# Attention and binarized FFN on one core: the first batch's x read as rows and turned by TensorE, the last batch's FFN by halves of its tokens

## What was changed

- x of batch 0 is read as rows, in two halves from two queues, straight into the tile that `weigh` reads anyway; TensorE transposes it into single PSUM banks, ScalarE rounds the high part, and VectorE instead of GpSimd takes the low part.
- Rows 4 to 7 of batch 0 are turned by TensorE as those of the last batch are; `carry(1, 0)` is gone.
- The rotary tables are stored once for q and k (256 KB each instead of 512 KB) and broadcast in `rotate`; they come from ScalarE's queue.
- Last batch: the FFN's up matmuls, gelu and split run for tokens 0 to 511 and then for 512 to 1023, in PSUM. The mean and variance of its two norms come from VectorE's `bn_aggr`; GpSimd keeps the power and the last product.
- The step lists of all five engines are new at the opening and in the last batches (only parts are shown).

```diff
@@ sync
+            sp.dma_start(xa[0][:, 0:TG, :], tokens_of(0)[:, 0:TG, :]).then_inc(s_x0_in[0], 16)
             sp.dma_start(w_raw[:, 0:D], wq[0]).then_inc(s_wqk_in, 16)
             sp.dma_start(w_raw[:, D:2 * D], wk[0]).then_inc(s_wqk_in, 16)
-            for n in (0, 1):
-                sp.dma_start(*stripe(0, n)).then_inc(s_xq_in, 16)
+            for n in range(NB):
+                sp.dma_start(*stripe(1, n)).then_inc(s_xq_in, 16)
...
-            sp.dma_start(cos_sb[:, :, :, :], cos_t).then_inc(s_table_in, 16)
-            sp.dma_start(sin_sb[:, :, :, :], sin_t).then_inc(s_table_in, 16)
...
-            stripes(1)
-            tokens(0)
+            tokens(1)
             stripes(2)
-            tokens(1)
             carry(0, 0)
             stripes(3)
-            carry(1, 0)
             carry(0, 1)
+            carry(1, 1)
@@ gpsimd
+            def second_rstd(h, c):
+                ts = slice(TG * h, TG * (h + 1))
+                before = LN2_STEPS * c + 5 * h
+                pool.wait_ge(s_ln2, before + 3)
+                pool.tensor_tensor(ln2[:, 7, ts], ln2[:, 5, ts], minus_half[:, ts], ALU.pow).then_inc(s_ln2, 1)
+                pool.wait_ge(s_ln2, before + 4)
+                pool.tensor_tensor(ln2[:, 6, ts], ln2[:, 4, ts], ln2[:, 7, ts], ALU.mult).then_inc(s_ln2, 1)
...
-            xT_low(0, 0)
-            xT_low(1, 0)
@@ tensor
+            def turn_x0(h):
+                pe.wait_ge(s_x0_in[h], 16)
+                dst = next_bank("x0T", h, 0)
+                for t in range(TG):
+                    ins = pe.transpose(dst[:, t * P:(t + 1) * P], xa[0][:, TG * h + t, :], ident[:, :])
+                ins.then_inc(s_xT[h], 1)
+            def up_half(h, q, c):
+                pe.wait_ge(s_x1T_lo[h], c + 1)
+                dst = next_pair("up_half", 2 * h + q, c)
+                for k in range(2):
+                    j = 2 * q + k
+                    pe.matmul(dst[:, half(k)], sgn1T[:, j, :], x1T_hi[:, half(h)], start=True, stop=False)
+                    ins = pe.matmul(dst[:, half(k)], sgn1T[:, j, :], x1T_lo[:, half(h)], start=False, stop=True)
+                ins.then_inc(s_up[2 * h + q], 1)
...
+                turn_x1(0, B - 1)
                 weigh(7, B - 1)
-                project_out(0, B - 1)
+                up_half(0, 0, B - 1)
+                up_half(0, 1, B - 1)
                 project_out(1, B - 1)
...
-                turn_x1(0, B - 1)
-                turn_x1(1, B - 1)
-                up(0, B - 1)
-                up(1, B - 1)
-                up(2, B - 1)
-                up(3, B - 1)
                 down(0, B - 2)
                 down(1, B - 2)
                 turn_y(0, B - 2)
                 turn_y(1, B - 2)
+                turn_x1(1, B - 1)
+                up_half(1, 0, B - 1)
+                up_half(1, 1, B - 1)
                 down_quarter(0, 0, B - 1)
...
@@ scalar
-            for n in (2, 3):
-                act.dma_start(xq[n * BLK:(n + 1) * BLK, :].rearrange("j (m i) -> j m i", i=BLK),
...
+            act.dma_start(xa[0][:, TG:NT, :], tokens_of(0)[:, TG:NT, :]).then_inc(s_x0_in[1], 16)
+            act.dma_start(cos_sb[:, :, :], cos_t).then_inc(s_table_in, 16)
+            act.dma_start(sin_sb[:, :, :], sin_t).then_inc(s_table_in, 16)
...
+            def gelu_half(h, j, c):
+                act.wait_ge(s_up[2 * h + j // 2], c + 1)
+                mine = pair_of["up_half", 2 * h + j // 2, c][:, half(j % 2)]
+                act.activation(mine, mine, ACT.Gelu, bias=b1_sb[:, j:j + 1], scale=alpha1[:, j:j + 1]
+                               ).then_inc(s_gelu[j], 1)
...
+            row_copy(4, 0)
...
+            y_half(0, B - 1)
             second_norm(0, B - 2)
             second_norm(1, B - 2)
             second_norm(2, B - 2)
-            y_half(0, B - 1)
@@ vector
+            def x0T_low(h):
+                dve.wait_ge(s_xT_hi[h], 1)
+                dve.tensor_tensor(xT_lo[:, half(h)], bank_of["x0T", h, 0][:, :], xT_hi[:, half(h)].bitcast(F32),
+                                  ALU.subtract).then_inc(s_xT_lo[h], 1)
+            def means(stat, ln, h, done, before):
+                ts = slice(TG * h, TG * (h + 1))
+                for t in tiles(h):
+                    ins = dve.bn_aggr(ln[:, 2:4, t], stat[:, t, :])
+                ins.then_inc(done, 1)
+                dve.wait_ge(done, before + 1)
+                dve.tensor_scalar(ln[:, 4, ts], ln[:, 2, ts], -1.0, None, ALU.mult).then_inc(done, 1)
+                dve.tensor_scalar(ln[:, 5, ts], ln[:, 3, ts], LN_EPS, None, ALU.add).then_inc(done, 1)
...
-            turn_row(4, 0)
...
-            turn_row(5, 0)
-            turn_row(6, 0)
-            turn_row(7, 0)
+            row_copy(4, 0)
...
```

More of the change, by code:

```diff
@@ L47, in attention_ffn_kernel @@
     LATE = GROUPS[1]
+    BY_PE = {rc: n + 1 for n, rc in enumerate((r, c) for c in (0, LAST) for r in LATE)}
     ctx = ExitStack()
@@ L129, in attention_ffn_kernel @@
         s_xq_in = sem("s_xq_in")
+        s_x0_in = [sem(f"s_x0_in{h}") for h in range(NG)]
         s_xa_in, s_stored = ([sem(f"{n}{i}") for i in range(2)] for n in ("s_xa_in", "s_stored"))
@@ L165, in tiles, with by_squares, carried, tokens_of @@
             return range(TG * h, TG * (h + 1))
+        def by_squares(r, c):
+            return sum((r, i) not in BY_PE for i in range(c + 1))
+        def carried(g, c):
+            return GROUP_IN * by_squares(GROUPS[g][-1], c)
         def live(c):
             return 0 <= c < B
+        def tokens_of(c):
+            return x[c].rearrange("(n p) d -> p n d", p=P)
         block = ctx.enter_context(nc.Block())
@@ L194, in stripes @@
             def stripes(c):
-                sp.wait_ge(s_xT[0], c)
-                sp.wait_ge(s_xT[1], c)
+                for h in range(NG):
+                    sp.wait_ge(s_xT[h], c)
                 for n in range(NB):
@@ L452, in wait_freed @@
                     pe.wait_ge(s_gelu[i], c + 1)
-                    if c == LAST and i > 0:
-                        pe.wait_ge(s_hid_lo[i], c + 1)
+                if task == "up_half":
+                    h, q = divmod(i, 2)
+                    for j in (2 * q, 2 * q + 1):
+                        pe.wait_ge(s_hid_lo[j], c + 1 + h)
                 if task == "rowT":
-                    pe.wait_ge(s_rowT_act[i], 1)
-                    pe.wait_ge(s_rowT_dve[i], 1)
+                    pe.wait_ge(s_rowT_act, BY_PE[i, c])
+                    pe.wait_ge(s_rowT_dve, BY_PE[i, c])
                 if task == "px":
@@ L483, in next_bank, with setup_turn_wv, setup_wvo @@
                 return bank_of[task]
+            def turn_x0(h):
[4 more added lines that the diff above has]
+                ins.then_inc(s_xT[h], 1)
+            def setup_turn_wv():
+                pe.wait_ge(s_wvo_in, 32)
+                pe.transpose(next_bank("wvo", 0, 0)[:, 0:P], wv_sb, ident[:, :]).then_inc(s_prep_pe, 1)
+            def setup_wvo():
+                pe.wait_ge(s_prep, 1)
+                pe.matmul(bank_of["wvo", 0, 0][:, P:P + D], wvT, wo_sb, start=True, stop=True).then_inc(s_prep_pe, 1)
             def setup_turn_sgn1():
@@ L519, in weigh @@
                 if r == 0:
[L520 to L523, removed]
+                    if c == 0:
+                        pe.wait_ge(s_x0_in[0], 16)
+                        pe.wait_ge(s_x0_in[1], 16)
+                    else:
+                        pe.wait_ge(s_xa_in[c % 2], 16 * ((c + 1) // 2))
+                if (r, c) in BY_PE:
+                    pe.wait_ge(s_rowT_act, BY_PE[r, c])
+                    pe.wait_ge(s_rowT_dve, BY_PE[r, c])
                 elif r == GROUPS[g][0]:
-                    pe.wait_ge(s_probT_in[g], GROUP_IN * (c + 1))
+                    pe.wait_ge(s_probT_in[g], carried(g, c))
                 if r % TG == 0:
@@ L895, in exponentials @@
                     act.wait_ge(s_rinv[r // TG], c)
-                if c == LAST and r - 3 in LATE:
-                    act.wait_ge(s_rowT[r - 3], 1)
-                elif r >= 3:
-                    act.wait_ge(s_turned[r - 3], c + 1)
-                elif c > 0:
-                    act.wait_ge(s_turned[(6, 7, 5)[r]], c)
+                if r >= 3 or c > 0:
+                    last = (r - 3, c) if r >= 3 else ((6, 7, 5)[r], c - 1)
+                    if last in BY_PE:
+                        act.wait_ge(s_rowT, BY_PE[last])
+                    else:
+                        act.wait_ge(s_turned[last[0]], by_squares(*last))
                 act.activation(prob[r % 3][:, 0:(r + 1) * P], pair_of["score", r, c][:, 0:(r + 1) * P], ACT.Exp,
@@ L908, in xT_high @@
                     act.wait_ge(s_qk[h], c)
-                act.activation(xT_hi[:, half(h)], xT[:, half(h)], ACT.Copy).then_inc(s_xT_hi[h], 1)
+                src = bank_of["x0T", h, 0][:, :] if c == 0 else xT[:, half(h)]
+                act.activation(xT_hi[:, half(h)], src, ACT.Copy).then_inc(s_xT_hi[h], 1)
             def tok_copy(h, c):
```

(127 more changed lines are left out.)

668 lines of the change are left out of this document (316 added, 352 removed).

## What the kernel has to compute

```python
q, k, v = x @ wq, x @ wk, x @ wv
q, k = fractional_rope(q) * DH**-0.5, fractional_rope(k) * DH**-0.5
p = softmax(q @ k.T - 1e30 * (i < j))
x = layernorm(x + (p @ v) @ wo)
h = gelu(x @ bw1.T + b1)          # bw = mean|w| of a row * sign(w)
x = layernorm(x + h @ bw2.T + b2)
```

## Baseline

| | before |
|---|---|
| time, median (three executions) | 306.39 us |
| the profiled execution: its own time / its span | 308.83 us / 307.0 us |
| busy TensorE matmul, weight load | 267.2 (87%), 234.6 (76%) us |
| busy VectorE, ScalarE, GpSimd | 230.6 (75%), 233.7 (76%), 175.8 (57%) us |
| mean granted TensorE clock | 0.962 of full speed |
| `turn_row` on VectorE (L1341), 60 instructions | 739 ns mean |
| `xT_low` on GpSimd (L307), 16 instructions | 1284 ns mean |
| DMAs that carry squares (L212) | 240 issues from the SyncE queue |

### Profiler output for the unedited kernel

The page is one execution under the profiler, slowest core; times in us unless marked ns, Lnnn a source line. Parts: engine busy times, 40 slices in busy tenths (PEclk is TensorE's granted clock), DMA queues, the critical chain, the costliest instruction groups (busy, mean ns, idle before and its releaser), DMA issues.

```text
span 307.0 us, 5699 instructions
## 1 busy us (share of the span) xinstructions
PE 267.2 (87%) x1797; PEld 234.6 (76%) x1797; DVE 230.6 (75%) x551; ACT 233.7 (76%) x385; POOL 175.8 (57%) x281
## 2 busy tenths in 40 slices
PE   0759779999998999999999999999999998959540
PEld 0649578887987898989898989898998897847320
DVE  2399999898988897799779977996696473550832
ACT  1246466555679979998899999887996996897852
POOL 1333424024366396639972884949279769796534
PEclk9969999999999999999999999999999999987985
DMA  9928286377539627652674157114932302002222
GB/s 154 226 64 147 61 135 153 80 111 163 155 74 176 158 52 112 150 136 50 108 166 126 46 138 173 24 46 123 268 83 66 88 2 72 0 0 68 63 71 74
DMA packets 62925, 31.97 MB, mean 104 GB/s; under 512 B 37808, under 2 KB 58800, under 8 KB 62896
## 3 DMA queue, kind: packets, MB, share of 16 engines
q1 hardware_dynamic: 60816, 31.35, 46.2%
q10 hardware_dynamic: 2080, 0.26, 0.6%
HBM read 10.23 MB, written 4.19 MB: 47 GB/s over the span
## 4 chain that ended last, share of the span: by engine, by line
PE 65%; SPq 12%; ACT 8%; DVE 4%; issue 4%; DMA 3%; POOL 2%; ACTq 0%; POOLq 0%; DVEq 0%
PE bank L530 17%; PE pair L510 12%; SPq L212 10%; PE bank L590 4%; PE pair L559 4%; PE bank L591 4%; PE pair L560 4%; PE bank L541 4%; DMA xq<-in_L_attn_x_dram 3%; PE bank L582 3%; ACT res L964 2%; PE pair L572 2%; PE bank L617 2%; PE bank L548 2%; PE pair L574 2%
## 5 line engine op out<-in xcount | busy, mean ns | idle before, releaser
L343 POOL TENSOR_TENSOR hid_lo<-hid,hid_hi 128x1024 fp32r<-128x1024 f32 x29 | 68.5, 2380 | 34.4 <-ACT hid_hi L949 34.4
L530 PE MATMUL bank<-probT,xa 128*128 128x128 f32 x576 | 68.6, 276 | 0.2 <-DMA probT<-turned 0.2
L530 PEld LDWEIGHTS bank<-probT,xa 128*128 128x128 f32 x576 | 66.4, 192 | 0.9 <-DMA probT<-turned 0.3
L902 ACT ACTIVATE prob<-pair,negmax 128x128 f32<-128x128 f32 (+3 forms) x64 | 47.3, 740 | 12.6 <-DVE negmax L1331 10.8
L1331 DVE TENSOR_REDUCE negmax<-pair 128x1 f32<-128x128 f32 (+3 forms) x64 | 47.2, 743 | 6.5 <-PE pair L513 6.3
L1341 DVE STREAM_TRANSPOSE turned<-prob 128x128 f32<-128x128 f32 (+7 forms) x60 | 43.0, 739 | 1.0 <-DMA probT<-turned 1.0
L510 PE MATMUL pair<-qkT_hi 128*128 128x512 f32 (+2 forms) x96 | 37.9, 395 | 3.3 <-ACT tok L916 2.0
L941 ACT ACTIVATE hid<-pair,b_sb,alpha 128x1024 f32<-128x1024 f32 x29 | 34.2, 1203 | 0.8 <-PE pair L560 0.6
L510 PE MATMUL pair<-qkT_hi,qkT_lo 128*128 128x512 f32 (+2 forms) x96 | 33.5, 349 | 0.0
L510 PE MATMUL pair<-qkT_lo,qkT_hi 128*128 128x512 f32 (+2 forms) x96 | 33.4, 348 | 0.0
L313 POOL TENSOR_TENSOR tok<-rot_cos,rot_sin 128x512 f32<-128x512 f32 x16 | 21.1, 1322 | 20.5 <-ACT tok L916 20.5
(11 more groups left out here) (97 smaller groups left out, 631.1 us busy)
## 6 DMA issues: line engine op xcount, KB each, us to landing
probT<-turned SPq DMA_DIRECT2D x112, 104.0 KB, 2.2
probT<-turned SPq DMA_DIRECT2D x128, 40.0 KB, 1.9
xa<-in_L_attn_x_dram SPq DMA_DIRECT2D x8, 512.0 KB, 4.5
xq<-in_L_attn_x_dram SPq DMA_DIRECT2D x30, 128.0 KB, 3.8
out_dram<-res SPq DMA_DIRECT2D x7, 512.0 KB, 3.5
cos_sb<-in_cos_dram SPq DMA_DIRECT2D x1, 512.0 KB, 4.5
sin_sb<-in_sin_dram SPq DMA_DIRECT2D x1, 512.0 KB, 6.0
hid<-in_L_ffn_w_dram SPq DMA_DIRECT2D x2, 256.0 KB, 5.2
```

Of the source, the lines that this page charges most:

```text
L343: pool.tensor_tensor(hid_lo[:, j, :], hid[:, j, :], hid_hi[:, j, :].bitcast(F32), ALU.subtract).then_inc(s_hid_lo[j], 1)
L530: ins = pe.matmul(bank_of["px", r // TG, c][:, me], xa[c % 2][:, j, :], probT[g][:, :, spot + j, :], start=j == 0, stop=j == r)
L902: act.activation(prob[r % 3][:, 0:(r + 1) * P], pair_of["score", r, c][:, 0:(r + 1) * P], ACT.Exp, bias=negmax[:, r:r + 1], accum_out=rows ...
```

## Forecast, written ahead of the run

TensorE was taken to bound the kernel, with 39.8 us idle to win; the opening worth about 3 + 2 - 3.8 = 1 us and the end 4, together 5, gave 301.0 us, range 295.0 to 307.0.

## Timing with the edit

The edit saved 4.3% of the run time.

The changed kernel takes 294.17 us (median of four executions, 292.43 to 294.66), the kernel before 306.78 beside it: ratio 0.957, 95% interval 0.9536 to 0.9603, 4.3% faster. On the chips of the experiments the kernel before took 308.2 to 308.3 us, so the kernels are compared by their ratios to it; one hundredth is 3.1 us. In two of the experiments (rows 4 to 7 by squares, and the filler) one execution of four was disturbed, at a lower clock and over 1.5% longer; it is in the median and not in the ratio.

A forecast was written before the change was run, and what follows sets the result against it.

The forecast's parts named there:

- What bounds the kernel: Whole kernel: TensorE bounds it, busy 267.2 of 307.0 us; its 39.8 us of idle time, at the two ends, are all to win.
- x as rows: Opening: x of batch 0 read as rows starts the first projection 3 us earlier, for 0.9 us of added TensorE transposes.
- Rows 4 to 7 on TensorE: Opening, batch 0: relieving VectorE wins 2 us of TensorE's idle time between 30 and 80 us; 26 transposes cost 2.9 us.
- The FFN by halves: Last batch: up matmuls of one half start before the other is normalised, filling idle time in 270 to 290 us: 3.5 us.
- The norm's means on VectorE: End, a last norm: GpSimd's seven small steps and power become VectorE's aggregate and the power, gaining 1 us.
- Half-size instructions on ScalarE: End: half-size instructions on ScalarE give back 0.5 us of the gain.
- The way to the other side: 3.8 us added TensorE work stays, TensorE awaits ScalarE's copies in the opening, last halves queue behind ScalarE's norms: 308 us; no separate chance.

## Review

### Why the prediction was wrong

The prediction was 301.0 us, with 295.0 to 307.0; the kernel takes 294.17. The main cause of the gain is in the last batches. With them alone changed the ratio to the kernel before is 0.9756, 7.5 us, where 4 were predicted; with the opening alone it is 0.9879, 3.7 us, where 1 was. Within the last batches it is two things together: the small steps of the norm factors taken from GpSimd, and the FFN by halves. The profiled executions are compared from a common point on: the same group of matmuls in the middle batches, where every kernel runs the same lists. Behind it the changed kernel is 9.0 us faster than before; it is 8.0 us slower with the small steps put back, 5.9 slower with the FFN whole, and 13.0 slower with both.

These are prices in the new order of the lists, and that order gains nothing by itself: with both parts undone and the lists kept it costs 3.9 us against the old lists, and the whole time is 1.0032 of before in spite of the new opening. So not all of the 8.0 us is a gain over the kernel before. About 4 of them (an estimate, from the 4.1 us that the hold-up alone cost in a run told below) are a loss that the new lists would bring in, VectorE's norms held up by GpSimd, and that the moved steps avoid; before, four such norms took 1.11 and 1.19 us, undisturbed.

- **What bounds the kernel.** The prediction said that TensorE's 39.8 us of idle time, at the two ends, are all there is to win. Right: idle time fell to 25.1 us, and its work hardly moved (267.2 to 265.5 us).
- **x as rows: first projection 3 us earlier, 0.9 us of transposes.** x itself came 3.0 us sooner (4.0 for 7.0 us), but the projection only 1.7 (9.85 to 8.11), because the key weight, landing at 6.4 us, became the last arrival, and VectorE splits it before it takes x's low part. With x by squares again the kernel was 2.6 us slower, about the 2.1 us that the two terms come to; that the size fits is in part luck, since the squares then landed 1.1 us later than in the kernel before.
- **Rows 4 to 7 on TensorE: 2 us of idle time won, 2.9 us of transposes paid.** This step failed in the opening. Put back on VectorE, the kernel was 4.8 us slower, though TensorE had fewer transposes to do: it waited 4.2 us for VectorE's weight set-up, 1.1 for its low part and 2.0 for the carried squares. VectorE was full from 30 to 40 us in the profile before, with TensorE at 7.1 of 10 there. The work taken off VectorE, with what stood behind it in its list, was the price, and not TensorE's transposes. The 4.8 us hold in the new order, where the weight set-up stands behind one of these rows; before, TensorE waited there 2.7 us for the low part and 0.4 for the set-up. Together with the 2.6 us for x they come to 7.4, more than the opening gained, so these prices do not add up to the gain, and the single tables and the new order of the opening were not tried by themselves. For the opening alone the profile shows 7.9 us less idle time (5 assumed) for 2.9 us more work (3.8 assumed): 5.0 us, where the prediction had 1.
- **The FFN by halves: 3.5 us.** The mechanism was right, the size too small: 5.9 us behind the common point. With the whole FFN all 16 up matmuls wait for the second half's norm, seven of them at the lower clock level (one every 0.43 us), and TensorE then waits 2.6 us for GpSimd's low part (2.7 in the kernel before), which the halves give to VectorE; the prediction did not count that.
- **The norm's means on VectorE: 1 us.** This term was mis-sized most: 8.0 us in the new lists, and some 4 (8.0 less the 4 us that the new lists bring in) against the kernel before. It priced only the last chain, from the last statistics to the last store, and for that it was about right: with the second norm alone back on GpSimd the kernel was 0.8 us slower by the ratios, which is not clear of the noise, and 2.15 behind the common point. The first norm has the same small steps, and in GpSimd's list they stand in front of three low parts of 2.38 us each. With them there, GpSimd runs back to back from 256.5 to 263.5 us, and VectorE's four norms of that half take 6.3 us instead of 1.1, though their factors are ready. A filler of 1.44 us on GpSimd for which nobody waits brought the same picture (5.98 us) and cost 3.8 us by the ratios, 4.1 behind the common point; TensorE waited 2.7 us for those norms. Of the 8.0 us about 4.1 are this exclusion and 2.15 the second norm. The remaining 1.7 were not isolated; the trace shows 0.8 us of them, in which the second half's norms waited for GpSimd's power.

  The Trainium skill, page "SBUF — State Buffer", section "Who interferes with whom", says that a VectorE `tensor_scalar` in a two-port mode and a GpSimd instruction take a shared pair of ports as an exclusive lock for a whole instruction. By that rule a norm in such a mode that comes behind a low part waits for its end, and the traces agree: the longest norm with the filler took 2.397 us, one low part 2.38.
- **Half-size instructions on ScalarE lose 0.5 us.** Not isolated; ScalarE was busy 1.5 us more in all (235.2 for 233.7).
- **The way to the other side, 308 us, with TensorE waiting for ScalarE's copies.** In the changed kernel TensorE waited 1.0 us in all for ScalarE's copies before turning those rows. One form of the kernel was no faster than before (308.8 us, ratio 1.0032), that of the new lists without the two parts they were made for, but there TensorE waited for VectorE's norms (3.9 us).

The clock gave something of its own. From 15 to 25 us the granted clock was 0.66 in the profile before and 1.00 in that of after. Seven profiled kernels had the new opening whole: the common point came at 90.1 us in three, all with a clock of 1.00 in that stretch, and between 91.6 and 92.5 in four, with 0.66 to 0.83. Between the changed kernel and the one with the new opening alone that is 2.4 us. So 2.4 of the 16.4 us between the profiled executions of before and after are not secured by the opening, and the medians (12.6 us apart) are the measure. Both profiled kernels with the old opening had 0.66; whether the new opening escapes the fall more often is open.

### What to carry to other kernels

- Price work taken off an engine by what stands behind it in that engine's list, and not only by the chain it was named for: 1.44 us put on an engine with slack cost 3.8 us, since it closed a gap that another engine used.
- A part put back into the new kernel gives its price in the new order. To know what it gained, look in the trace of the old kernel whether the same wait was there: the norms that took 6.3 us with the steps put back had taken 1.11 us before the change.
- VectorE's `tensor_scalar` from SBUF to SBUF beside back-to-back low parts of 2.38 us on GpSimd took 5.98 us for four, and 1.11 us in a gap. Look for groups whose mean grows with the same shape (here a mean of 441 ns for 361, with a median of 341 for 342): the profile counts such waiting as busy time.
- A new order of the lists and the parts that it was made for have to be judged together: without them it was 3.9 us slower than the old one.

### What the hardware showed

- A blocked VectorE instruction shows no idle time: the norms of one shape, 128x128, took 304 ns at least, 341 in the median and 2387 at most in the kernel with all factors on GpSimd.
- Back-to-back GpSimd instructions did not keep VectorE out for good: beside three low parts of 7.0 us in all, four norms took 1.1, 2.4, 2.4 and 0.3 us, so one got in after each low part.
- The same opening on the same data ran with a clock of 1.00 from 15 to 25 us in one profile, and with 0.57 and 0.74 in the two halves of that stretch in another, for 2.4 us. The four executions of the changed kernel had mean granted clocks of 0.986, 0.977, 0.978 and 0.974, so the clock differs between executions of one kernel. The Trainium skill, page "TensorE: Matmul & The Clock Gate", Part 1, says that the number of slow matmuls at the start varies from run to run of one kernel. In both traces the clock was 1.00 up to 15 us and the fall came after that; whether this fall too comes and goes within one kernel is not shown, as each kernel was profiled once.
